# Latent attention with the query and key rotation weights of each head multiplied into one 384x128 matrix

### Which function is being tuned?

```python
q_hk = (hidden_q @ Wq.T).reshape(Bv, Sv, H, K)                # H = 16 heads, K = 128
q_big = jnp.einsum('bshk,hkq->bshq', q_hk, w_kc_q)            # 384 per head
q_big = _apply_rope(q_big, sin_q[None, :, None, :], cos_q[None, :, None, :])
kv_r = _apply_rope(kv_c, sin_k[None], cos_k[None])            # the rotated context, 128 wide
q_r = jnp.einsum('bshq,hqr->bhsr', q_big, W_qr)               # R = 64
k_r = jnp.einsum('bld,hdr->bhlr', kv_r, W_kr)                 # R = 64
scores = jnp.einsum('bhsr,bhlr->bhsl', q_r, k_r)
attn = jax.nn.softmax(scores, axis=-1)
ctx_c = jnp.einsum('bhsl,bld->bhsd', attn, kv_r)
ctx_lat = jnp.einsum('bhsd,hkd->bhsk', ctx_c, w_kc_kv)
ctx = ctx_lat.transpose(0, 2, 1, 3).reshape(Bv, Sv, H * K)
return ctx @ Wo.T
```

### What was edited?

The host no longer puts the two rotation weights into the head's weights, whose columns fall from 1,536 to 1,024. It hands them over as a tensor of their own, w_qk, 64 x 16 x 512 in f32 (2,048 KB), which is loaded at the start of the norm. Beside the norm, TensorE multiplies them per head into a 384x128 matrix with three f32 matmuls, ScalarE copies it to bf16 (qkh) and VectorE subtracts for the low half (qkl). In the units the key product krt and its copy to kr are gone; qrt multiplies by qkh and qkl, its copy qr has 128 rows instead of 64, and the scores take the transposed rotated context kvT (f32) as keys. hk now waits for hkl of the unit before, not for kr.

```diff
-W_Q, W_KQ, W_QR, W_KR = KD * P, NQP * P, NQC * P, P
-W_HEAD = W_Q + W_KQ + W_QR + W_KR
+W_Q, W_KQ, W_QK = KD * P, NQP * P, NQC * P
+W_HEAD = W_Q + W_KQ
...
+def latent_qk_weights(wqr, wkr):
+
+    q = wqr[:, Q_ORDER].transpose(2, 0, 1)
+    return np.concatenate([q, wkr.transpose(2, 0, 1)], 2)
...
             for g in range(NB):
                 act.wait_ge(kT_ps, g + 1)
-                act.activation(kh[:, g * 512:(g + 1) * 512], bank(c, g), ACT.Copy).then_inc(kh_ready, 1)
+                act.activation(kvT[:, g * 512:(g + 1) * 512], bank(c, g), ACT.Copy).then_inc(kh_ready, 1)
...
-            for g in range(NB):
-                dve.wait_ge(kh_ready, g + 1)
-                s = slice(g * 512, (g + 1) * 512)
-                dve.tensor_tensor(kl[:, s], bank(c, g), kh[:, s], ALU.subtract).then_inc(kl_ready, 1)
...
                 sp.dma_start(wk[:], d["w_kckv"].rearrange("h k d -> k h d")).then_inc(wk_in, 16)
+                sp.dma_start(wqk[:], d["w_qk"]).then_inc(wqk_in, 16)
...
                     pe.matmul(bank(c, 4 + h % 2), wk[:, h, :], wo[:, h % 4, :], start=True, stop=True).then_inc(c_ps, 1)
+                    pe.wait_ge(wqk_in, 16)
+                    wait(pe, qkl_ready, h - 1)
+                    for a in range(NQC):
+                        ins = pe.matmul(bank(c, 6 + h % 2)[:, a * P:(a + 1) * P], wqk[:, h, a * P:(a + 1) * P], wqk[:, h, W_QK:],
+                                        start=True, stop=True)
+                    ins.then_inc(qk_ps, 1)
...
                     act.activation(at(ch, h), bank(c, 4 + s), ACT.Copy).then_inc(ch_ready, 1)
+                    act.wait_ge(qk_ps, h + 1)
+                    act.activation(at(qkh, h), bank(c, 6 + s)[:, 0:W_QK], ACT.Copy).then_inc(qkh_ready, 1)
...
                     dve.tensor_tensor(at(cl, h), bank(c, 4 + s), at(ch, h), ALU.subtract).then_inc(cl_ready, 1)
+                    dve.wait_ge(qkh_ready, h + 1)
+                    dve.tensor_tensor(at(qkl, h), bank(c, 6 + s)[:, 0:W_QK], at(qkh, h), ALU.subtract).then_inc(qkl_ready, 1)
...
-                def kr_copy(i, s):
-                    act.wait_ge(kr_ps, i + 1)
-                    wait(act, s_ps, i - 3)
-                    act.activation(at(kr, i % 4), b_hk[0:DR2, :], ACT.Copy).then_inc(kr_ready, 1)
...
-                    act.activation(qr[:], b_qr[0:DR2, :], ACT.Copy).then_inc(qr_ready, 1)
+                    act.activation(qr[:], b_qr, ACT.Copy).then_inc(qr_ready, 1)
...
-                                   (2, qr_copy), (1, y_high(1)), (2, kv_copy), (0, kr_copy), (3, ctx_high),
+                                   (2, qr_copy), (1, y_high(1)), (2, kv_copy), (3, ctx_high),
                                    (1, y_high(2))], peel=4, cuts=[U - NB])
...
-                    wait(pe, kr_ready, i)
+                    wait(pe, hkl_ready, i)
...
-                def krt(i, s):
-                    pe.wait_ge(hkl_ready, i + 1)
-                    split_matmul(pe, b_hk, (cols(wh, i, W_HEAD - P, P), cols(wl, i, W_HEAD - P, P)),
-                                 (tokens(kh[:], i), tokens(kl[:], i)), True, True).then_inc(kr_ps, 1)
...
-                        a = W_Q + W_KQ + cc * P
-                        ins = split_matmul(pe, b_qr, (cols(wh, i, a, P), cols(wl, i, a, P)),
+                        ins = split_matmul(pe, b_qr, tuple(at(w, i // NB)[:, cc * P:(cc + 1) * P] for w in (qkh, qkl)),
...
-                        ins = pe.matmul(b_s[:, jj], qr[:, jj], at(kr, i % 4)[:, jj], start=True, stop=True)
+                        ins = pe.matmul(b_s[:, jj], qr[:, jj], tokens(kvT[:], i)[:, jj], start=True, stop=True)
...
-                                  (4, out(1)), (3, ctx), (2, scores), (0, krt), (0, big(0)), (0, big(1)),
+                                  (4, out(1)), (3, ctx), (2, scores), (0, big(0)), (0, big(1)),
```

More of the change, by code:

```diff
@@ L2084, in latent_tables, with latent_weights, stage_latent_prepare @@
     return np.ascontiguousarray(q), table(DC2)
-def latent_weights(wq, kcq, wqr, wkr):
+def latent_weights(wq, kcq):
     out = np.zeros((NH2, P, W_HEAD), np.float32)
     out[:, :, 0:W_Q] = wq.reshape(NH2, P, KD, P).transpose(0, 3, 2, 1).reshape(NH2, P, W_Q)
[L2093 to L2097, removed]
-    return out
-def stage_latent_prepare(c, d, kvr, kh, kl):
+    out[:, :, W_Q:] = kcq[:, :, np.concatenate([Q_ORDER, Q_SWAPPED])]
+    return out
+def latent_qk_weights(wqr, wkr):
+    q = wqr[:, Q_ORDER].transpose(2, 0, 1)
+    return np.concatenate([q, wkr.transpose(2, 0, 1)], 2)
+def stage_latent_prepare(c, d, kvr, kvT):
     nc = c.nc
@@ L2111, in stage_latent_prepare @@
         tab = c.sb("lp_tab", [P, 2, DC2], ctx=tmp)
-        k_in, steps, kv_ready, kT_ps, kh_ready, kl_ready = (sem(x) for x in ("kv_loaded", "steps", "kv_ready", "kT_psum", "kh_ready", "kl_ready"))
+        k_in, steps, kv_ready, kT_ps, kh_ready = (sem(x) for x in ("kv_loaded", "steps", "kv_ready", "kT_psum", "kvT_ready"))
         half = DC2 // 2
@@ L2164, in stage_latent @@
         kvr = sb("kvr", [P, NT, DC2])
-        kh, kl = sb("kh", [P, NT * P], BF16), sb("kl", [P, NT * P], BF16)
-        stage_latent_prepare(c, d, kvr, kh, kl)
+        kvT = sb("kvT", [P, NT * P])
+        qkh, qkl = sb("qkh", [P, NH2, W_QK], BF16), sb("qkl", [P, NH2, W_QK], BF16)
+        stage_latent_prepare(c, d, kvr, kvT)
         zh, zl = sb("zh", [P, KD, NT * P], BF16), sb("zl", [P, KD, NT * P], BF16)
@@ L2177, in stage_latent @@
             wk, wo = c.sb("l1_wk", [P, NH2, DC2], ctx=early), c.sb("l1_wo", [P, 4, D], ctx=early)
+            wqk = c.sb("l1_wqk", [DR2, NH2, W_QK + DC2], ctx=early)
+            wqk_in, qk_ps, qkh_ready, qkl_ready = sem("wqk_loaded"), sem("qk_psum"), sem("qkh_ready"), sem("qkl_ready")
             wk_in, wo_in = sem("wk_loaded"), [sem(f"wo_loaded_{s}") for s in range(4)]
@@ L2211, in stage_latent @@
         hkh, hkl = sb("hkh", [P, 2, 512], BF16), sb("hkl", [P, 2, 512], BF16)
-        kr = sb("kr", [DR2, 4, 512])
         A, B = sb("A", [P, NQC, 512]), sb("B", [P, NQC, 512])
         yh, yl = sb("yh", [P, 2 * NQC, 512], BF16), sb("yl", [P, 2 * NQC, 512], BF16)
-        qr = sb("qr", [DR2, 512])
+        qr = sb("qr", [P, 512])
         ex = sb("exp", [P, 2, 512])
@@ L2220, in stage_latent @@
         wh_ready, wl_ready = sem("wh_ready"), sem("wl_ready")
-        hk_ps, kr_ps, big_ps, qr_ps, s_ps, pT_ps, ctx_ps, out_ps = (sem(x + "_psum") for x in ("hk", "kr", "big", "qr", "scores", "pT", "ctx", "out"))
-        hkh_ready, kr_ready, kvg_ready, pT_ready, qr_ready, xh_ready, yh_ready, exp_ready = (
-            sem(x + "_ready") for x in ("hkh", "kr", "kvg", "pT", "qr", "ctxh", "yh", "exp"))
+        hk_ps, big_ps, qr_ps, s_ps, pT_ps, ctx_ps, out_ps = (sem(x + "_psum") for x in ("hk", "big", "qr", "scores", "pT", "ctx", "out"))
+        hkh_ready, kvg_ready, pT_ready, qr_ready, xh_ready, yh_ready, exp_ready = (
+            sem(x + "_ready") for x in ("hkh", "kvg", "pT", "qr", "ctxh", "yh", "exp"))
         hkl_ready, ab_ready, a_part, xl_ready, x_done, mx_ready, sub_ready, sum_ready, rs_ready = (
@@ L2656 @@
         "qk_ln": np.stack([np.broadcast_to(i["L1_attn_" + n], (P, P)) for n in ("q_norm_w", "q_norm_b", "k_norm_w", "k_norm_b")], 1),
-        "w_latent": latent_weights(i["L1_xattn_Wq"], i["L1_xattn_w_kc_q"], i["L1_xattn_W_qr"], i["L1_xattn_W_kr"]),
+        "w_latent": latent_weights(i["L1_xattn_Wq"], i["L1_xattn_w_kc_q"]),
+        "w_qk": latent_qk_weights(i["L1_xattn_W_qr"], i["L1_xattn_W_kr"]),
         "w_kckv": i["L1_xattn_w_kc_kv"], "w_lo": i["L1_xattn_Wo"].T,
```

### What did one profiled run look like?

The page is one execution under the profiler, slowest core; times in us unless marked ns, Lnnn a source line. Parts: engine busy times, 40 slices in busy tenths (PEclk is TensorE's granted clock), DMA queues, the critical chain, the costliest instruction groups (busy, mean ns, idle before and its releaser), DMA issues. The chain is left out here.

```text
span 3868.8 us, 61974 instructions
## 1 busy us (share of the span) xinstructions
PE 3244.1 (84%) x17538; PEld 2011.6 (52%) x17538; DVE 2858.2 (74%) x4632; ACT 1533.1 (40%) x2546; POOL 1769.6 (46%) x1168
## 2 busy tenths in 40 slices
PE   3389973899898446789898989959999999978999
PEld 1168841688575423356565656625555555544444
DVE  5789967899776563579888888866777777775555
ACT  3577735677343121133232323334444444432111
POOL 1289932899311045244344342206665666641221
PEclk9689986899899568889999999979999999998999
DMA  3100011000201163210101000020000000000001
GB/s 123 44 1 0 0 44 44 1 0 0 60 19 39 75 211 80 91 39 1 38 0 38 0 0 0 0 87 17 17 8 16 16 16 16 8 19 25 24 24 43
DMA packets 56662, 124.52 MB, mean 32 GB/s; under 512 B 9580, under 2 KB 19292, under 8 KB 53888
## 3 DMA queue, kind: packets, MB, share of 16 engines
q1 hardware_dynamic: 50368, 113.64, 8.3%
q0 software_dynamic: 3920, 8.44, 1.1%
q10 hardware_dynamic: 2288, 1.34, 0.1%
HBM read 102.76 MB, written 20.64 MB: 32 GB/s over the span
## 5 line engine op out<-in xcount | busy, mean ns | idle before, releaser
L709 DVE TENSOR_TENSOR_SCAN X<-wq_in,pair 128x1024 f32<-128x1024 f32 x256 | 562.4, 2264 | 49.5 <-ACT wq_in L674 24.5
L751 POOL TENSOR_TENSOR X<-X,cbc 128x1024 f32<-128x1024 f32 x256 | 539.8, 2137 | 22.8 <-DVE X L709 19.9
L803 PE MATMUL pair<-X,ident_f 128*128 128x256 f32 x2048 | 486.8, 381 | 14.4 <-POOL X L751 14.4
L803 PEld LDWEIGHTS pair<-X,ident_f 128*128 128x128 f32 x2048 | 371.5, 191 | 64.6 <-POOL X L751 19.9
L674 ACT ACTIVATE wq_in<-dt,A 128x508 f32 (+1 forms) x512 | 325.3, 707 | 131.7 <-DVE X L709 131.5
L2331 POOL TENSOR_TENSOR l_yl<-l_A,l_yh 128x512 bf16<-128x512 f32 x192 | 222.1, 1157 | 275.4 <-ACT l_yh L2298 275.4
L1858 POOL TENSOR_TENSOR g_rstd<-g_var,minus_half 128x5 f32<-128x5 f32 x64 | 102.2, 1597 | 518.6 <-DVE g_var L1963 518.6
L1062 PE MATMUL pair<-g_wh,g_zh 128*128 (+2 forms) x768 | 267.3, 348 | 24.8 <-POOL g_wl L1757 23.0
L2360 DVE SCALAR_TENSOR_TENSOR X<-pair,l_rsum,X 128x512 f32 (+1 forms) x256 | 190.4, 746 | 106.4 <-PE pair L1064 106.4
L1063 PE MATMUL pair<-g_wl,g_zh 128*128 (+2 forms) x768 | 267.1, 348 | 0.0
L1064 PE MATMUL pair<-g_wh,g_zl 128*128 (+2 forms) x768 | 267.1, 348 | 0.0
(11 more groups left out here) (415 smaller groups left out, 8343.3 us busy)
## 6 DMA issues: line engine op xcount, KB each, us to landing
l_wf<-in_w_latent SPq DMA_DIRECT2D x16, 768.0 KB, 4.2
g_wf<-in_w_qkv SPq DMA_DIRECT2D x4, 2560.0 KB, 8.9
ff_wf<-in_ff_w SPq DMA_DIRECT2D x11, 768.0 KB, 4.3
cbc<-c_rows SPq DMA_DIRECT2D x8, 1024.0 KB, 7.4
ex_wf<-in_ex_w SPq DMA_DIRECT2D x8, 1024.0 KB, 5.9
ex_kept<-kept_counts SPq DMA_DIRECT2D x7, 1024.0 KB, 8.0
expert_sums<-moe_zeros SPq DMA_DIRECT2D x1, 4864.0 KB, 14.7
w_in_f<-in_w_in SPq DMA_DIRECT2D x1, 4096.0 KB, 13.4
```

Source lines behind the costliest of these rows:

```text
L709: dve.tensor_tensor_scan(hst[:, k % RING, :], a, PR[k % 2][:], 0.0, ALU.mult, ALU.add).then_inc(h_ready, 1)
L751: g.tensor_tensor(hst[:, k % RING, :], hst[:, k % RING, :], cbc[:, nq, b0 * SN * P:(b0 + 2) * SN * P], ALU.mult).then_inc(hc_ready, 1)
L803: ins = pe.matmul(out, c.ident_f[:], src[:, :, n, :], start=False, stop=(nq == NST // SN - 1 and p == 1 and n == SN - 1))
```

### What were the times without the change?

| | value |
|---|---|
| median of three runs | 3871.68 us |
| the profiled execution, its own time | 3870.51 us |
| its span | 3868.8 us, 61,974 instructions |
| TensorE busy over the span | 84% |
| VectorE, ScalarE, GpSimd busy | 74%, 40%, 46% |
| mean granted TensorE clock | 0.921 |
| the stretch from 3000 to 3400 us: TensorE busy, per 100 us | 96.8 us, clock 1.00 |
| the same stretch: VectorE, ScalarE, GpSimd, per 100 us | 74, 44, 60 us |
| loads of one head's weights (l_wf), 16 of them | 768 KB each, 4.2 us from issue to landing |
| load of w_in_f (4,096 KB, another stage) | 13.4 us from issue to landing |

### Did it help?

The edit saved 1.5% of the run time.

| | before | after |
|---|---|---|
| median | 3871.78 us (4 runs beside it) | 3811.41 us (4 runs) |
| ratio after to before, 95% interval | | 0.9845, 0.9829 to 0.9860 |
| span of the profiled execution | 3868.8 us | 3810.0 us |
| mean granted TensorE clock | 0.921 | 0.918 |
| start of ScalarE's first and last copy kvg in the units | 2623.6, 3452.0 | 2639.3, 3394.2 |

The kernel became 60.4 us faster. ScalarE copies kvg once per unit, so the starts of that copy are a clock for the units. The units give 73.5 us; the first copy comes 15.7 us later than before, which is the price of the work beside the norm; what follows the units is the same within 1 us.

A forecast was written before the change was run, and what follows sets the result against it. The prediction took TensorE to set the pace in the 64 units. Its terms, -41.5 - 18 - 2 + 10 + 3 = -48.5 us, gave 3823 us, 8 times in 10 between 3807 and 3842.

The forecast's parts named there:

- The key product's matmuls: In the 64 units: dropping krt's three matmuls per unit takes 64 x 3 x 0.216 = 41.5 us off TensorE's path.
- The hidden wait: At each head's first hk: about 1.2 us of each 1.6 us wait for GpSimd's low weights goes, 18 us.
- The step that failed: In the units: the change removes krt's three matmuls and adds none, so 41.5 us, with no term for the scores.
- The norm: Sixteen turns, each 0.6 us longer by a VectorE subtraction: 10 us; the 2,048 KB load delays the first product: 3 us.
- the smaller pieces and the lost subtractions: Before the first unit: smaller pieces and the lost kl subtractions save about 2 us.
- The way to a slower kernel: In the units: VectorE's fixed order behind the scores sets the pace; only the norm's 13 us remain, 3885 us; slower 0.02.

### Why was the prediction right in direction and too small by a term?

I forecast 3823 us (3807 to 3842), 48.5 us less than before; it became 3811.4 us, 60.4 us less. The main cause is that TensorE sets the pace in the 64 units and has less to do in each: a turn fell from 12.88 to 11.93 us, 0.65 us of it for the three matmuls of the key product and 0.30 us because the scores no longer run on 64 rows. Once per head about 1.05 us of waiting for weights went besides. The work beside the norm cost 15.7 us. Point by point:

**The key product's matmuls: right.** I said that TensorE sets the units' pace and that three dropped matmuls of 0.216 us in 64 units give 41.5 us. With three such matmuls put back into the changed kernel, and nothing else, a turn took 12.58 us instead of 11.93, and the kernel 3841.3 us, 27.8 us below before instead of 60.4. By ScalarE's copy kvg, made once per unit, the time from the first unit to the last grew by 29.5 us with them, so they are worth that, or 30 to 33 by the medians, and not 41: 7.6 us of waiting for weights fell into the same time, and the first and last turns of the pipeline did not get longer. This is the largest single cause of the gain.

**The hidden wait: right in mechanism, 3 us too large.** I said that ScalarE's wait for the key product and its copy to kr made GpSimd's last piece of the next head's weights late, and that 18 of 24.4 us of TensorE's waits would go. They fell to 9.4 us, by 15.0. In the kernel before, only moving that copy behind two others took the waits to 1.8 us and the time down by 19.4 us. The 3 us are missing because TensorE reaches hk still 0.30 us earlier than I had counted, by the scores: with the scores cut back to 64 rows in the changed kernel, the turn at a head's boundary exceeded the others by 0.41 us where it was 1.76 before, 1.35 us saved each time against the 1.2 that I forecast; in the changed kernel the excess is 0.71. That GpSimd's last piece also became shorter (0.91 to 0.67 us) is part of this, and no run parts it from the copy.

**The step that failed: that the change "adds none there", with the scores priced at no change.** My sum for TensorE in the units had only the three dropped matmuls, and took the scores for unchanged, since they are the same four f32 matmuls. Their contraction went from 64 to 128 rows, and that made the surroundings 0.29 us faster per unit: 0.98 to 0.89 us ahead of them, 1.09 to 0.89 us behind. With the scores of the changed kernel cut to 64 rows, both distances were back and the kernel took 3823.1 us. With zeros added to make them 128 rows high in the kernel before, it took 3852.1 us, 18.5 us less than before, although the work had doubled on paper. This is the term of about 18 us that I left out; in the changed kernel 13.5 us of it are seen between the first unit and the last, as the rest falls into the waits for the weights. The Trainium skill, TensorEngine Tiling (Array Packing), "Key Properties" under "Tiling Modes", says that changing the tiling mode drains TensorE. The traces agree, as far as they can: the records name the tile 64*128 among neighbours of 128*128, and 0.30 us per unit go when all are 128*128. That it is a drain and not something else about the lower tile is not separated by any run here.

**The norm: the turns right, the load undersized.** I said 0.6 us for each of sixteen turns; they grew by 0.50 us, to 2.31. For the 2,048 KB load I allowed 3 us; VectorE stood idle 10.12 us ahead of the first product, where it had stood 0.81. The load landed 20.6 us after its issue, behind the load of wk, and the loads of wo queued behind it. I had taken the rate of a 4,096 KB load on 128 partitions, and then put most of it into slack without looking when the first product starts. With the load cut into four, the idle time was 4.01 us, and the kernel's time could not be told from that of the changed kernel. The Trainium skill, SBUF — State Buffer, "Door 1: The DMA port swizzle", states that a transfer into partitions 0 to 63 reaches 8 of 16 ports, 196 GB/s where 128 partitions got 328 at 1 MiB. By that, 2.1 MB take about 11 us alone, an estimate from that page; the 20.6 us measured here include the queue, and no run here parts the two. I had no term for the clock either: after its idle time TensorE was granted 0.50 from 2567 to 2576, 0.62 from 2576 to 2583 and 1.00 from 2583 on, and with three more f32 matmuls to run at that level the first two turns took 4.33 and 2.86 us. The kernel before starts these turns below full clock too (0.50 until 2570, 0.74 to 2572), with less to run, and they took 1.82 and 1.71 us; with the load in four the stall was 6 us shorter and the first turn still took 4.33, so the length of the stall isn't what made it long.

In all the first unit came 15.7 us later, where I had 13 less 2. The first product came 6.1 us later: 9.3 us more of idle time, less 1.2 us that the norm began earlier without the kl subtractions, less 2.1 us by which VectorE's statistics ahead of it ran faster. The products took 36.7 us from first to last instead of 26.1, and the first wait for weights was 4.9 us instead of 5.8. The 2 us that I gave the smaller pieces and the lost subtractions came out (0.9 and 1.2); the 2.1 us of the statistics were luck.

**The way to a slower kernel, that VectorE's order behind the scores takes over the pace, didn't open.** VectorE rose from 74% to 79% busy in the units and held nothing up that could be seen: a turn shrank by 0.95 us, which is the 0.65 and the 0.30 that TensorE was relieved of.

The sum closes: -41 (matmuls, 63 turns) - 18 (height of the scores) - 15 (waits) is -74 for the units, where 73.5 us were measured; with 15.7 us for the norm the kernel is 58 us faster, where the span fell by 58.8 us. Agreement to the microsecond is partly luck, since the first and last turns shrank less than the others. That the result lies inside my range is in part luck too: the 18 us left out would alone have carried it to 3805 us, below the range, and 3 us too much for the waits and nearly 5 too little for the norm took some of them back.

### What carries over to other kernels?

Where TensorE sets the pace, count not only the matmuls that a change drops but also where the tile's height changes between neighbours: here one run of 64-row matmuls among 128-row ones cost 0.30 us each time, and padding it with zeros was worth 18 us of 3871. Look for the wait that comes once per outer loop and follow it back through the engines' fixed orders; here one ScalarE copy moved two places was worth 19 us without any work saved. Price a load that the first product needs by when it and what is queued behind it land, not by its bytes alone; in pieces in the order of use it held the first product up by 6 us less here, though a shorter time of the kernel was not shown.

### What did the runs show of the hardware that was not expected?

- The four f32 score matmuls of 128 columns (eight records in the trace) took 0.89 us to the next matmul when they and all their neighbours had 128 rows. With the scores on 64 rows, the distance from the context matmuls to them was 0.09 us longer (0.98 for 0.89), and the one from them to the next matmul on 128 rows 0.20 us longer (1.09 for 0.89).
- VectorE's sixteen statistics instructions at the head of the norm took 11.69 us in the kernel before and its three variants, and 9.59 us in the changed kernel and its three variants, with the same shapes and the same code line: 0.73 against 0.60 us from one to the next. That is 2.1 us of the changed kernel's gain, and no run here shows why.

The two rows, before and after:

```profile
2552.55 11.69 DVE L146 BATCH_NORM_STATS2 ln_stats<-X  x16 [1.02 <-PEq L2108]
```

```profile
2551.39 9.59 DVE L146 BATCH_NORM_STATS2 ln_stats<-X  x16 [5.00 <-PEq L2110]
```
